# Batch 3's top-k moved behind the third layer norm of batches 0 and 1, one deviation moved ahead of three row scatters, and identity matmuls put into four waits of TensorE

## The chip, the cores and the metric

One core of one Trainium2 chip runs the kernel. The metric is the device time of the whole program in microseconds (us). The kernel before took 481.18 us, the median of 3 runs (475.88 to 481.41).

## What is computed

Four batches of 256 tokens with 256 features go through two gated layers; a context of 64 features gives attention-like scores. Cut to what matters here:

```python
x = x + tanh(g_xattn[0]) * adjacency(ctx, layernorm(x))   # top-k (76 of 256) of each row of q k^T
x = x + tanh(g_ffn[0])   * dense_ffn(layernorm(x))        # 4 experts, token t goes to expert t % 4
x = x + tanh(g_xattn[1]) * softmax(masked(q k^T * layernorm(x)))
x = x + tanh(g_ffn[1])   * routed_ffn(layernorm(x))       # 64 experts, 8 of them per token
```

The top-k of the first line finds, for every row of 256 similarities, the 76th largest, and sets what is smaller to zero.

## The kernel before

Everything is float32. A tile is 128 tokens, so a batch is two tiles and there are 8 tiles (`NT`). Each engine runs its own list of instructions, written out by hand, and engines meet only at semaphores; the order in each list is therefore the schedule.

**Top-k** (`keep_top(b, first, end)`, L970 to L990, on VectorE): 10 rounds, each of which takes the 8 largest of a row (`max`, L978) and strikes them out (`match_replace`, L982), for both tiles of a batch; round 10 needs no striking out. Then the adjacency is cut (L989). The rounds of batches 0, 1 and 2 come early in the list of VectorE. Those of batch 3 are in two pieces: rounds 1 to 4 (`FIRST_CUT = 4`) at L1123, ahead of `add_layer0(0)`, and rounds 5 to 10 at L1133, behind `statistics(3, 1)`, the statistics of the last layer norm of batches 0 and 1.

**What follows on VectorE**: `choose_experts(0)` and `(1)` pick 8 experts per token from the router's logits; `place_rows(0)` and `(1)` compute where in DRAM each token's row goes (`place_at`, L1090); `mix_adjacencies(3)` and `statistics(1, 3)` start batch 3's layer 0; then come the products of the dense layer (`up_times_silu`, L1023), the rest of the layers of batches 2 and 3, their `choose_experts` and `place_rows`, a count of rows per expert (L1157 to L1189) and `pick_weights` (L1111), 64 pairs of small instructions. Only behind these stand the copies for the routed experts (`copy_slots_t`, L1203).

**GpSimd** computes each layer norm's inverse deviation (`inverse_deviation(n, b)`, L437 and L439) and issues the indirect DMAs that scatter token rows of 320 floats to their experts' lists in DRAM (`place_rows(b, from, to)`, L470): 16 scatters per batch, 128 rows each, 64 in all. Both stand in one list: 4 scatters of batch 0, the deviation (1, 3), the other 12 scatters of batch 0 and 6 of batch 1, the deviation (2, 2), 2 scatters, (2, 3), 4 scatters, (3, 2), 4 scatters, (3, 3), and then the 32 scatters of batches 2 and 3.

**TensorE** transposes, projects, runs the dense layer (`expert_gate_up0`, L598; `expert_down0`, L587; `transpose_y0`, L609), transposes the normed rows for the router (L577), computes logits (L620) and ranks (L647, L648), and from L693 on works off the routed experts: transpose the rows, gate and up (L704), down (L713). Results go to 8 banks of PSUM, used in turn up to L682: fill number i goes to bank `i % N_BANKS` and waits until fill `i - N_BANKS` has been copied out (`begin`). From L693 on banks 0 to 5 are named directly, and the last stage (L759) sums into all 8.

**SyncE** loads the rows of the first routed experts as soon as all 64 scatters have landed (L366 to L369).

## Time and profile before

| | |
|---|---|
| time, median of 3 runs | 481.18 us (475.88 to 481.41) |
| the profiled execution: its time, its span | 477.24 us, 475.5 us |
| busy: TensorE matmul, VectorE, GpSimd, ScalarE | 297.3, 211.7, 209.2, 114.7 us |
| mean granted clock of TensorE | 0.821 of full |

All times below are us from the start of the span. The stages are: top-k of batches 0 to 2 up to about 77 us; layers 0 and 1 of batches 0 and 1 up to about 100 us; the row scatters with the layers of batches 2 and 3 beside them up to about 211 us; the routed experts up to about 432 us; the sum over each token's 8 picks up to the end. An idle time is shown in brackets behind a row with the engine that ended it; "issue" means that the profile shows nothing that the engine waited for.

### The profile page before, as it was taken

The numbers are of one execution on the slowest core, as the hardware profiler recorded it, in microseconds if no ns is written. First come the engines' busy times: TensorE is split into PE (matmuls) and PEld (weight loads), VectorE is DVE, ScalarE is ACT, GpSimd is POOL, SyncE is SP. The second block draws the span as 40 slices with busy tenths as digits, with TensorE's granted clock in tenths as the row PEclk, the third lists the DMA queues.
The fourth block names the chain that finished last, engine by engine and source line by source line (L and its number), as shares of the span: only waits on it lengthen the run. The fifth ranks groups of instructions, "written<-read, shape, count | busy, mean of one in ns | idle before, by whom it ended". The sixth has DMA issues, their size and how long they took to land.

```text
span 475.5 us, 5528 instructions
## 1 busy us (share of the span) xinstructions
PE 297.3 (63%) x1546; PEld 241.5 (51%) x1546; DVE 211.7 (45%) x925; ACT 114.7 (24%) x261; POOL 209.2 (44%) x252
## 2 busy tenths in 40 slices
PE   5894483144651421013897987888888878971697
PEld 2432382133541320013775876677776767850586
DVE  0999999993008652236232223222222323222153
ACT  2264433412024330000332222222222322320000
POOL 2720122107725577730455655464664555653000
PEclk9999996555955555555998899998999989997799
DMA  4999963403311233353567777675776766322992
GB/s 117 371 338 306 338 213 107 139 1 114 134 55 56 84 116 133 124 171 105 176 202 210 218 220 221 181 223 172 224 219 180 206 207 184 98 64 59 385 309 96
DMA packets 47374, 84.12 MB, mean 177 GB/s; under 512 B 10453, under 2 KB 28249, under 8 KB 46320
## 3 DMA queue, kind: packets, MB, share of 16 engines
q1 hardware_dynamic: 38128, 64.87, 44.0%
q0 software_dynamic: 9216, 18.90, 11.7%
q8 instruction: 13, 0.21, 0.2%
q14 instruction: 17, 0.14, 0.1%
HBM read 48.07 MB, written 39.85 MB: 185 GB/s over the span
## 4 chain that ended last, share of the span: by engine, by line
PE 51%; DVE 18%; issue 17%; ACT 4%; POOL 3%; another core or an unknown queue 3%; DMA 2%; SPq 0%; POOLq 0%; DVEq 0%; ACTq 0%
PE psum L704 18%; PE psum L713 12%; PE psum L759 6%; PE psum L693 4%; PE psum L598 3%; DVE work L982 3%; DVE top L978 3%; DVE xn L1111 2%; POOL expert_rows L470 2%; DVE stats L954 2%; PE psum L530 2%; PE psum L524 2%; PE psum L587 1%; DMA sim<-token_picks 1%
## 5 line engine op out<-in xcount | busy, mean ns | idle before, releaser
L493 POOL DMA_INDIRECT token_picks<-down_w,target x126 | 115.6, 918 | 108.2 <-ACT down_w L921 68.3
L704 PE MATMUL psum<-gu_w,wgu 128*96 128x192 f32 x504 | 100.1, 344 | 24.3 <-issue 12.9
L704 PEld LDWEIGHTS psum<-gu_w,wgu 128*96 128x96 f32 x504 | 81.6, 172 | 28.3 <-issue 14.0
L470 POOL DMA_INDIRECT expert_rows<-x_rows,place_at x64 | 62.5, 977 | 34.5 <-issue 34.5
L713 PE MATMUL psum<-proj_t,gu_w 96*96 96x256 f32 x252 | 67.5, 391 | 14.7 <-DVE gu_w L1208 11.8
L1208 DVE TENSOR_TENSOR gu_w<-gu_w,psum 96x192 f32<-96x192 f32 x63 | 22.0, 349 | 86.9 <-ACT gu_w L915 48.0
L915 ACT ACTIVATE gu_w<-psum 96x192 f32<-96x192 f32 x63 | 20.7, 328 | 154.8 <-PE psum L704 123.6
L713 PEld LDWEIGHTS psum<-proj_t,gu_w 96*96 96x96 f32 x252 | 40.9, 168 | 27.2 <-DVE gu_w L1208 15.2
L921 ACT COPY down_w<-psum 96x512 f32<-96x512 f32 x63 | 36.6, 580 | 43.4 <-PE psum L713 21.9
L1203 DVE COPY gu_w<-psum 128x384 f32<-128x384 f32 x63 | 34.4, 547 | 0.2 <-issue 0.2
L437 POOL TENSOR_TENSOR rstd<-var_eps,minus_half 128x2 f32<-128x2 f32 (+1 forms) x13 | 10.4, 802 | 53.0 <-DVE var_eps L960 52.6
L693 PE MATMUL psum<-ident,gu_w 96*128 96x96 f32 x108 | 14.3, 260 | 30.1 <-DMA gu_w<-expert_rows 30.1
L693 PEld LDWEIGHTS psum<-ident,gu_w 96*128 96x128 f32 x108 | 12.7, 150 | 34.6 <-DMA gu_w<-expert_rows 31.2
L598 PE MATMUL psum<-xn_t,gu_w 128*128 128x128 f32 x128 | 22.1, 328 | 8.6 <-issue 6.9
L978 DVE MAX8 top<-work 128x8 f32<-128x256 f32 x72 | 26.8, 413 | 0.0
L982 DVE MATCH_REPLACE8 work<-top,work 128x256 f32<-128x256 f32 x64 | 25.7, 408 | 0.0
L598 PEld LDWEIGHTS psum<-xn_t,gu_w 128*128 128x128 f32 x128 | 19.9, 237 | 10.8 <-issue 9.6
L577 PE MATMUL psum<-ident,x_rows 128*128 128x128 f32 x16 | 4.3, 428 | 28.8 <-ACT x_rows L816 28.8
L577 PEld LDWEIGHTS psum<-ident,x_rows 128*128 128x128 f32 x16 | 2.9, 217 | 30.0 <-issue 30.0
L530 PE MATMUL psum<-proj_t 64*128 64x256 f32 x32 | 14.7, 642 | 2.6 <-ACT proj_t L779 1.0
L1202 DVE COPY target<-gu_w 96x2 uint32<-96x2 uint32 x27 | 4.6, 170 | 26.0 <-PE psum L693 16.3
L1111 DVE SCALAR_TENSOR_TENSOR xn<-order,rw 128x64 f32<-128x64 f32 x64 | 10.5, 220 | 11.4 <-issue 11.2
(178 smaller groups left out, 394.7 us busy)
## 6 DMA issues: line engine op xcount, KB each, us to landing
expert_rows<-empty_rows SPq DMA_DIRECT2D x1, 15360.0 KB, 66.6
wgu<-in_L_ffn_w_gate_up SPq DMA_DIRECT2D x65, 192.0 KB
gu_w<-expert_rows SPq DMA_DIRECT2D x28, 240.0 KB
proj_t<-in_L_ffn_w_down SPq DMA_DIRECT2D x65, 96.0 KB
sim<-expert_rows SPq DMA_DIRECT2D x18, 240.0 KB
work<-expert_rows SPq DMA_DIRECT2D x18, 240.0 KB
gu_w<-in_L_ffn_gate_up_proj SPq DMA_DIRECT2D x4, 512.0 KB, 8.2
sim<-token_picks SPq DMA_DIRECT2D x2, 1024.0 KB, 5.6
```

The source lines that it names most:

```text
L470: pool.indirect_dma_start(rows_dram, bass.IndirectOffsetOnAxis(ap=place_at[:, t, k:k + 1], axis=0), x_rows[:, t, :], None).then_inc(placed ...
L493: pool.indirect_dma_start(picks_dram, bass.IndirectOffsetOnAxis(ap=target[0:SLOTS, e % T_RING, i:i + 1], axis=0), y_slots[0:SLOTS, n, i, : ...
L530: last = pe.matmul(bank(fill[b])[:, h * S:(h + 1) * S], proj_t[:, 2 * layer, t * P:(t + 1) * P], proj_t[:, 2 * layer + 1, b * S:(b + 1) * ...
L598: last = pe.matmul(bank(fill)[:, ic * TE:(ic + 1) * TE], gu_w[:, e, k, c:c + P], xn_t[:, k, half * HALF + e * TE:half * HALF + (e + 1) * T ...
L693: last = pe.transpose(psum[:, e % 2, k * CAP + i * SLOTS:k * CAP + (i + 1) * SLOTS], x_slots[n][0:SLOTS, i, k * P:(k + 1) * P], ident[0:SL ...
L704: last = pe.matmul(psum[0:I1, 2 + e % 2, part * CAP:(part + 1) * CAP], wgu[:, n, k, part * I1:(part + 1) * I1], x_slots_t[:, e % 2, k, :], ...
L713: last = pe.matmul(psum[0:SLOTS, 4 + e % 2, i * D:(i + 1) * D], h1_t[:, e % 2, i * SLOTS:(i + 1) * SLOTS], wd[:, n, :], start=True, stop=True)
L759: last = pe.matmul(psum[:, t, 0:D], diag[:, t % 2, k, :], picks[t % K_RING][:, k * D:(k + 1) * D], start=k == 0, stop=k == TOP_K_EXPERTS - 1)
L921: act.copy(y_slots[0:SLOTS, n].rearrange("p i d -> p (i d)"), psum[0:SLOTS, 4 + e % 2, 0:SUBS * D]).then_inc(y_ready, 1)
L978: dve.max(top8[:, t, r], (work if r else sim)[:, t]).then_inc(top8_ready, 1)
L982: dve.match_replace(work[:, t], top8[:, t, r], (work if r else sim)[:, t], REMOVED).then_inc(rest_ready, 1)
L1203: dve.tensor_copy(x_slots_t[:, e % 2].rearrange("p k n -> p (k n)"), psum[:, e % 2, 0:KC * CAP]).then_inc(xt_copied, 1)
```

## The change

Batch 3's top-k stands in one piece where its second part stood. The deviation (1, 3) stands behind one scatter instead of four. The banks used in turn are now 7 (`ROTATED`), and the eighth takes the results of `keep_clock(n)`, which issues n matmuls of the 128x128 identity with itself; nobody reads them. It is called with 40, 5, 16, 56 and 12 at five places of TensorE's list, the last behind a new wait for all row scatters.

```diff
+ROTATED = 7
-FIRST_CUT = 4
         def bank(i):
-            return psum[:, i % N_BANKS, :]
+            return psum[:, i % ROTATED, :]
...
-            place_rows(0, 0, 4)
+            place_rows(0, 0, 1)
             inverse_deviation(1, 3)
-            place_rows(0, 4, PICKS)
+            place_rows(0, 1, PICKS)
             place_rows(1, 0, 6)
             inverse_deviation(2, 2)
...
             def begin(i):
-                if i >= N_BANKS:
-                    emptied(pe, i - N_BANKS)
+                if i >= ROTATED:
+                    emptied(pe, i - ROTATED)
...
+            def keep_clock(n):
+                for _ in range(n):
+                    pe.matmul(psum[:, ROTATED, 0:P], ident[:], ident[:], start=True, stop=True)
...
             transpose_y0(1)
+            keep_clock(40)
             transpose_normed(F_XNT2, x_rows, x_rows_ready, 0)
+            keep_clock(5)
             transpose_normed(F_XNT2, x_rows, x_rows_ready, 1)
...
             transpose_adj(3)
+            keep_clock(16)
             transpose_normed(F_XNT, xn, xn_ready, 3)
...
             transpose_y0(3)
+            keep_clock(56)
             for b in (2, 3):
                 transpose_normed(F_XNT2, x_rows, x_rows_ready, b)
...
             total_over = load_over(pe)
+            for b in range(B):
+                pe.wait_ge(placed[b], 16 * HB * TOP_K_EXPERTS)
+            keep_clock(12)
...
             dve.wait_ge(pen_ready, NT)
-            keep_top(3, 0, FIRST_CUT)
             for b in (0, 1):
                 add_layer0(b)
...
                 statistics(3, b)
-            keep_top(3, FIRST_CUT, ROUNDS)
+            keep_top(3, 0, ROUNDS)
             choose_experts(0)
```

GpSimd's list around the moved deviation, of the kernel before (L437 and L439 are a deviation, L470 a scatter):

```order
L470 DMA expert_rows<-x_rows,place_at 65728x320 x4
L437 TENSOR_TENSOR rstd<-var_eps,minus_half 128x2
L439 TENSOR_TENSOR shift<-neg_mean,rstd 128x2
L470 DMA expert_rows<-x_rows,place_at 65728x320 x18
L437 TENSOR_TENSOR rstd<-var_eps,minus_half 128x2
L439 TENSOR_TENSOR shift<-neg_mean,rstd 128x2
```

and of the kernel after the change:

```order
L470 DMA expert_rows<-x_rows,place_at 65728x320
L437 TENSOR_TENSOR rstd<-var_eps,minus_half 128x2
L439 TENSOR_TENSOR shift<-neg_mean,rstd 128x2
L470 DMA expert_rows<-x_rows,place_at 65728x320 x21
L437 TENSOR_TENSOR rstd<-var_eps,minus_half 128x2
L439 TENSOR_TENSOR shift<-neg_mean,rstd 128x2
```

The first deviation, (1, 3), moved ahead of three scatters; 21 instead of 18 now stand between it and (2, 2).

VectorE's list where batch 3's top-k ends and the choice of experts begins, of the kernel before (the row of L960 ends `statistics(3, 1)`; the first row of L1064 begins `choose_experts(0)`):

```order
L960 TENSOR_SCALAR var_eps<-mv 128x2
L978 MAX top<-work 128x8 x2
L982 MATCH_REPLACE work<-top,work 128x256 x2
L978 MAX top<-work 128x8 x2
L982 MATCH_REPLACE work<-top,work 128x256 x2
...
L989 SCALAR_TENSOR_TENSOR adj<-sim,top,adj 128x256 x2
L1064 MAX l_top<-logits 128x8 x2
```

and of the kernel after, whose lines are 11 further down:

```order
L971 TENSOR_SCALAR var_eps<-mv 128x2
L989 MAX top<-sim 128x8 x2
L993 MATCH_REPLACE work<-top,sim 128x256 x2
L989 MAX top<-work 128x8 x2
L993 MATCH_REPLACE work<-top,work 128x256 x2
...
L1000 SCALAR_TENSOR_TENSOR adj<-sim,top,adj 128x256 x2
L1075 MAX l_top<-logits 128x8 x2
```

There it begins with round 1, which reads `sim`; before it began with round 5, which reads `work`. Rounds 1 to 4 are now between `statistics(3, 1)` and `choose_experts(0)`.

TensorE's list at the two ends of the dense layer of batches 2 and 3, as a difference:

```order
 L567 MATMUL psum<-ident,adj 128x128 x4
+L640 MATMUL psum<-ident 128x128 x16
 L577 MATMUL psum<-ident,xn 128x128 x4
...
 L609 MATMUL psum<-ident,y_t 128x128 x8
+L640 MATMUL psum<-ident 128x128 x56
 L577 MATMUL psum<-ident,x_rows 128x128 x4
```

The rows with L640 are the added identity matmuls, 16 ahead of the transposes of batch 3 and 56 ahead of those for the router of batch 2.

## Rows read from the trace of the kernel before

**Rows 1.** The page: busy time of each engine, and granted clock in 40 slices.

```profile
PE 297.3 (63%) x1546; PEld 241.5 (51%) x1546; DVE 211.7 (45%) x925; ACT 114.7 (24%) x261; POOL 209.2 (44%) x252
PEclk9999996555955555555998899998999989997799
```

**Rows 2.** The timeline of GpSimd, 60 to 230 us: start, duration, row.

```profile
105.88 1.24 POOL L470 DMA_INDIRECT expert_rows<-x_rows,place_at  x1 [12.85 <-issue]
107.42 0.96 POOL L470 DMA_INDIRECT expert_rows<-x_rows,place_at  x1 [0.30 <-issue]
...
110.95 0.74 POOL L437 TENSOR_TENSOR rstd<-var_eps,minus_half 128x2 f32<-128x2 f32 x1
111.77 0.20 POOL L439 TENSOR_TENSOR shift<-neg_mean,rstd 128x2 f32<-128x2 f32 x1
112.13 1.04 POOL L470 DMA_INDIRECT expert_rows<-x_rows,place_at  x1 [0.16 <-issue]
...
133.76 0.96 POOL L470 DMA_INDIRECT expert_rows<-x_rows,place_at  x1 [0.30 <-issue]
145.95 0.72 POOL L437 TENSOR_TENSOR rstd<-var_eps,minus_half 128x2 f32<-128x2 f32 x1 [11.22 <-DVE var_eps L960]
...
166.39 1.04 POOL L470 DMA_INDIRECT expert_rows<-x_rows,place_at  x1 [3.34 <-issue]
...
205.81 0.96 POOL L470 DMA_INDIRECT expert_rows<-x_rows,place_at  x1 [0.30 <-issue]
```

**Rows 3.** The timeline of VectorE, 60 to 222 us.

```profile
70.97 0.74 DVE L978 MAX8 top<-sim 128x8 f32<-128x256 f32 x2
...
76.41 0.40 DVE L982 MATCH_REPLACE8 work<-top,work 128x256 f32<-128x256 f32 x1
77.42 0.75 DVE L1014 SCALAR_TENSOR_TENSOR xs<-psum,tg,xs 128x512 f32<-128x512 f32 x1 [0.61 <-PE psum L609]
...
100.69 0.35 DVE L1064 MAX8 l_top<-logits 128x8 f32<-128x64 f32 x2
...
109.45 0.18 DVE L960 TENSOR_SCALAR var_eps<-mv 128x2 f32<-128x2 f32 x1
```

**Rows 4.** The timeline of TensorE's matmuls, 0 to 230 us.

```profile
67.33 0.63 PE L567 MATMUL psum<-ident,adj 128*128 128x128 f32 x4 [1.16 <-DVE adj L989]
...
90.94 1.09 PE L577 MATMUL psum<-ident,x_rows 128*128 128x128 f32 x4 [12.71 <-ACT x_rows L816]
...
121.39 1.95 PE L598 MATMUL psum<-xn_t,gu_w 128*128 128x128 f32 x16
124.02 1.13 PE L587 MATMUL psum<-h_t,down_w 128*128 128x128 f32 x8 [0.67 <-issue]
124.98 0.39 PE L598 MATMUL psum<-xn_t,gu_w 128*128 128x128 f32 x2
...
136.12 0.80 PE L598 MATMUL psum<-xn_t,gu_w 128*128 128x128 f32 x2 [0.33 <-issue]
...
142.62 1.97 PE L609 MATMUL psum<-ident,y_t 128*128 128x128 f32 x8 [0.70 <-ACT y_t L828]
158.14 1.09 PE L577 MATMUL psum<-ident,x_rows 128*128 128x128 f32 x4 [13.55 <-ACT x_rows L816]
159.96 1.97 PE L620 MATMUL psum<-router,xn_t 128*128 128x64 f32 x8 [0.74 <-ACT xn_t L821]
...
221.19 2.88 PE L704 MATMUL psum<-gu_w,wgu 128*96 128x192 f32 x8 [8.18 <-DVE gu_w L1203]
```

**Rows 5.** Matmul busy time (count), granted clock, DMA share, GB/s, by stretch.

```profile
72.00:79.00 7.00, 3.03 (x15) 0.67 0.31 86
79.00:88.00 9.00, 0.00 (x0) 0.50 0.74 215
117.00:125.00 8.00, 7.33 (x58) 0.89 0.34 123
```

**Rows 6.** The same for all engines: PE, PEld, DVE, ACT, POOL busy, then clock.

```profile
147.00:166.40 19.40, 4.90 (x28) 3.84 (x28) 13.72 (x66) 6.77 (x19) 12.87 (x17) 0.50 0.23 85
...
182.90:211.30 28.40, 0.00 (x0) 0.00 (x0) 4.92 (x37) 0.00 (x0) 18.29 (x19) 0.50 0.38 134
211.30:219.30 8.00, 1.64 (x8) 1.22 (x8) 7.79 (x103) 0.00 (x0) 0.00 (x0) 0.50 0.87 242
```

## Prediction

> **What bounds the kernel now.** I read first the busy times and the clock: TensorE's matmuls fill 63% of the span, and its clock is at full speed early and from about 225 us on, at about half in between [rows 1]. So the routed experts (225 to 430 us) are TensorE's, and the change issues nothing in them; what it can do is start them earlier or later. I read next the timeline of GpSimd, because it paces the stretch ahead of them: 64 row scatters of one kind, each 0.96 us with 0.30 us before the next, 1.27 us apiece, from 105.88 us to 206.8 us [rows 2]. 64 x 1.27 is 81.3 us of these 100.9; five deviations take about 1.1 us each; the rest is two waits, 11.22 us ahead of the deviation (2, 2) at 145.95 and 3.34 us ahead of batch 2's scatters at 166.39 [rows 2]. GpSimd's waits are therefore what a reader is to look at: the first is for VectorE's `var_eps` of batch 2, which ends a chain through the dense layer on TensorE; the second is for batch 2's places. From 166.39 us on 32 scatters follow without a wait.
>
> Behind the last scatter VectorE is late too. Between 182.9 and 211.3 us it ran 37 instructions in 28.4 us, though they need 4.92 us, and right behind, 103 in 8 us [rows 6]. While many scatters run, VectorE's instructions come out one by one with nothing waited for; when they are over it catches up. TensorE shows the same: 16 matmuls of L598 took 1.95 us at 121.39, and the next 16, from 124.98 to 136.92, took 11.9 us [rows 4]. That stall begins 19.1 us after the first scatter (105.88) and ends 2.2 us after the last one of the run of 22 (133.76 + 0.96) [rows 2, 4]. I call it the scatter stall. What makes it I can't read from the trace; where it falls is what decides this change.
>
> **The change, part by part.**
>
> Top-k. Rounds 1 to 4 ran from 70.97 to 76.81 us, 5.84 us, and then VectorE still waited 0.61 us for TensorE's transposes of `y_t` at 77.42 [rows 3]. Taking the rounds out there gives nothing: the same transposes end the wait, which is now about 6.4 us. Putting them behind `statistics(3, 1)` delays all that follows by 5.84 us: `choose_experts(0)` goes from 100.69 to 106.5, the first scatter from 105.88 to 111.7, and `var_eps` of (1, 3) from 109.63 (109.45 + 0.18) to 115.5 [rows 2, 3]. The logits of batches 0 and 1 were there before 100.69, so nothing else is late with them. Price: +5.84 us on this chain.
>
> The deviation (1, 3). Before, GpSimd came to it at 110.95, when its four scatters were over, 1.3 us after `var_eps` was there. Now one scatter ends at about 113.0 and GpSimd waits till 115.5; the pair L437, L439 starts at about 115.6 instead of 110.95, +4.6 us. So 1.2 us of the 5.84 come back. The next scatter moves from 112.13 to 116.7, also +4.6 us [rows 2].
>
> The 21 scatters. They end at 116.7 + 21 x 1.27 = 143.4 us, where 18 ended at 134.7 and GpSimd then waited 11.22 us. The deviation (2, 2) can thus start at 143.4 at the earliest, 2.5 us before its 145.95 of now [rows 2]. The wait of 11.22 us is gone if `var_eps` of batch 2 is there by then.
>
> Is it? The chain from the deviation (1, 3) to it took 35.0 us (110.95 to 145.95), of which the stall is about 10 (11.9 less 1.95) [rows 2, 4]. It starts at 115.6 now. Bounds: without any stall it ends at 115.6 + 25 = 140.6, and GpSimd's 143.4 is what counts: -2.5 us. With the matmuls held until 2.2 us after the last of the 21 scatters (145.6), and the 9.0 us from 136.92 to 145.95 behind that, it ends at 154.6: +8.7 us. Between them I go by when the stall begins. The first scatter now stands alone, 3.7 us ahead of the run, so I count 19.1 us from 116.7 and get 135.8. TensorE's second 16 matmuls of L598, at 124.98 before, come at 129.6 and are over at 131.5; the down products and the 8 transposes of `y_t` follow in about 4 us. They just escape, and I take -2.5 us.
>
> What the stall hits instead is what stands in its way between 135.8 and about 155, since GpSimd no longer rests: VectorE's instructions for the layers of batches 2 and 3. Under the stall one came per 0.77 us (37 in 28.4 us) [rows 6]. Before they ran in GpSimd's loosest stretch, 145.95 to 166.39. Lower bound 0 (GpSimd waits for them itself, and in its waits the stall drains). Upper bound: 20 instructions in the 15 us up to 155 at 0.77 instead of 0.29 us (19.4 / 66), some 9.6 us, of which GpSimd's lead of about 2.5 us hides some: +6. I take +1.5 us, nearer the lower end, because from 147 to 166.4 us, with ten scatters among them, VectorE got 66 instructions done in 19.4 us, 13.72 of them busy [rows 6].
>
> Identity matmuls. Each is a matmul of the kind of L577: at half clock 8 take 1.97 us, at full 8 take 1.13 (about 0.22 and 0.11 us more for one more) [rows 4]. 40 of them after 78.6 us take at most 8.9 us and end by 87.5, ahead of 90.94: hidden by VectorE. What they warm (transposes and logits of batches 0 and 1) ends before VectorE comes to it, the more so with the top-k in between: 0. The 5 fit into 2.3 us. The 16 run from about 110.4 to 114 and batch 3's rows come at 117.8: hidden. The 12 stand behind all scatters, take 2.7 us at most, and TensorE waits there for VectorE until 221.19 us anyway [rows 4]: 0. The 56 stand behind `transpose_y0(3)`, in a wait of 13.55 us before the transposes at 158.14 [rows 4]: 12.4 us at half clock, 6.3 at full, hidden if they aren't stalled. Stalled as L598 was, 0.74 us each (11.9 / 16), they would fill the wait and more: 56 x 0.74 is 41 us. From 135.8 on some 26 would go by 155 and the other 30 by 161.6, about when the rows are due. I take 0, with +3 us as the upper bound.
>
> Their use: batch 2's 4 transposes and 8 logit matmuls stand on the path, 1.09 and 1.97 us at half clock; at full, 4 took 0.63 and 8 took 1.13 [rows 4], so at best -1.3 us. But the clock was at half by 79 to 88 us though TensorE had worked until about 78 [rows 5], and here it would be idle for some 10 us between the 56 and the transposes. I take 0 of 0 to -1.3. The Trainium skill, "TensorE: Matmul & The Clock Gate", in its part on the HAM clock gate, says that activity releases the throttle and idling brings it back. By it padding pays only if it reaches the useful work; the trace agrees in that 0.89 of the clock was granted in 117 to 125 us, in dense work, and 0.50 in the idle stretch. By the rule with padding that reaches, the sum would be lower by 1.3 us.
>
> The rotation over 7 banks lets a fill wait for the one 7 back. The nearest case in the dense layer is `down` of the last expert waiting for `y_t`'s copy of the first, long done: 0.
>
> Sum: -2.5 + 1.5 = -1.0 us at 166.39, and the 32 scatters, the load and VectorE's catching up shift with it. 477.24 - 1.0 = 476.2 us for a profiled execution. The median of the runs shown is 3.9 us above the profiled one: 480.2, rounded to 480 us.
>
> **Rivals.**
>
> The stall hits the dense layer again (chance 0.15). Against me: the stall may begin by the count of instructions, not of scatters, and the chain moved by the same 4.6 us as the run. For me: three scatters fewer ahead. It then lasts till 145.6 and +8.7 us reach the end: 489.9 us. It decides if the stall begins before about 131 us. This is the case on the other side.
>
> The top-k's delay simply passes on (0.15). If the stall costs the same 10 us as before, `var_eps` of batch 2 comes at 150.6, +4.6 us: 485.8 us. The identity matmuls do nothing.
>
> Clock and stall both go my way (0.20). GpSimd's -2.5, the warm router -1.3, and VectorE, 1.3 us earlier in each of two routers relative to the scatters, gets 2.6 us more of its `pick_weights` done before the stall, of which 103 instructions remained for 8 us after it [rows 6]: 480.2 - 1.5 - 1.3 - 2.6 = 474.8 us. With fewer stalls in the experts too it could pass 471.
>
> My own case has 0.50, with 475 to 485 as its own range.
>
> **How the numbers follow.** Two per cent, about what a measurement of this kernel can tell from no change, is 9.6 us: 471.6 and 490.8. Faster: a good third of the third rival (0.07), and what I can't see of how the experts' own stalls fall, 0.10: 0.17. Slower: less than half of the first rival (0.06) and as much for a heavier stall of VectorE or the 56: 0.12. Within: 0.71. Range 471 to 488.
>
> **What would show it.** Right: the first scatter at about 111.7 us; the deviation (1, 3) at about 115.6; no wait, or under 2 us, ahead of (2, 2), at about 143.5; L598's 64 matmuls over by 132 us; batch 2's first scatter at 165 to 167; clock 0.5 at its transposes. Wrong: gaps inside L598 as now; (2, 2) later than 147; the 56 identity matmuls spread over more than 15 us and the transposes behind them late; VectorE's instructions one by one between 144 and 155 us; full clock at batch 2's router.

## The result, and the profile after

The changed kernel took 486.66 us (median of ten runs, 484.06 to 492.36) against 479.16 us before (ten runs, 475.88 to 481.41): a ratio of 1.0157, with a 95% interval of 1.0118 to 1.0195. It is slower by 7.5 us, where 480.0 was forecast. The median lies inside the stated range of 471 to 488, but the time rose where a small gain was forecast. One of the ten, 492.36, ran at a lower granted clock (0.77, the others 0.84 to 0.87) and is not in the ratio. The profiled execution took 488.68 us, with a span of 486.9 us, against 477.24 and 475.5 before.

The page of the changed kernel shows the new work: 258 more matmul instructions than the 1546 of [rows 1], and a clock that is higher in the first half.

```profile
PE 333.4 (68%) x1804; PEld 276.0 (57%) x1804; DVE 211.3 (43%) x925; ACT 114.3 (23%) x261; POOL 209.3 (43%) x252
...
PEclk9999997867956955556899989979998989975699
...
L640 PE MATMUL psum<-ident 128*128 128x128 f32 x258 | 38.0, 321 | 25.6 <-DMA expert_rows<-x_rows,place_at 25.6
```

All 258 belong to L640, the identity matmuls. The change calls for 129 of them (40 + 5 + 16 + 56 + 12), so each is two instructions.

GpSimd's timeline in the changed kernel answers to [rows 2]; the last number in brackets is the idle time ahead of the row.

```profile
111.77 1.24 POOL L470 DMA_INDIRECT expert_rows<-x_rows,place_at  x1 [18.59 <-issue]
115.59 0.77 POOL L437 TENSOR_TENSOR rstd<-var_eps,minus_half 128x2 f32<-128x2 f32 x1 [2.58 <-DVE var_eps L971]
...
116.79 1.04 POOL L470 DMA_INDIRECT expert_rows<-x_rows,place_at  x1 [0.16 <-issue]
...
142.21 0.96 POOL L470 DMA_INDIRECT expert_rows<-x_rows,place_at  x1 [0.30 <-issue]
154.00 0.72 POOL L437 TENSOR_TENSOR rstd<-var_eps,minus_half 128x2 f32<-128x2 f32 x1 [10.82 <-DVE var_eps L971]
...
173.29 1.04 POOL L470 DMA_INDIRECT expert_rows<-x_rows,place_at  x1 [2.19 <-issue]
```

The wait ahead of the deviation (2, 2) is still there, 10.82 us where it was 11.22, and (2, 2) comes at 154.00 instead of 145.95: +8.05 us. Batch 2's first scatter is at 173.29 instead of 166.39, +6.90 us, so 1.15 us of the 8.05 came back in between. From there the difference stays: the last scatter is at 212.74 (+6.93), the first gate/up matmul at 228.19 (+7.00).

TensorE's timeline, against [rows 4]:

```profile
117.90 0.63 PE L577 MATMUL psum<-ident,xn 128*128 128x128 f32 x4 [1.82 <-ACT xn L827]
119.27 3.84 PE L598 MATMUL psum<-xn_t,gu_w 128*128 128x128 f32 x32 [0.73 <-ACT xn_t L832]
122.94 1.06 PE L587 MATMUL psum<-h_t,down_w 128*128 128x128 f32 x8
123.83 1.95 PE L598 MATMUL psum<-xn_t,gu_w 128*128 128x128 f32 x16
125.83 1.13 PE L587 MATMUL psum<-h_t,down_w 128*128 128x128 f32 x8
126.80 0.85 PE L598 MATMUL psum<-xn_t,gu_w 128*128 128x128 f32 x5
128.09 0.59 PE L598 MATMUL psum<-xn_t,gu_w 128*128 128x128 f32 x3 [0.45 <-issue]
130.22 0.50 PE L598 MATMUL psum<-xn_t,gu_w 128*128 128x128 f32 x3 [1.54 <-issue]
...
144.85 2.05 PE L587 MATMUL psum<-h_t,down_w 128*128 128x128 f32 x8 [9.79 <-issue]
...
150.66 1.97 PE L609 MATMUL psum<-ident,y_t 128*128 128x128 f32 x8 [0.70 <-ACT y_t L839]
152.43 14.19 PE L640 MATMUL psum<-ident 128*128 128x128 f32 x112
166.45 0.60 PE L577 MATMUL psum<-ident,x_rows 128*128 128x128 f32 x4
167.79 1.10 PE L620 MATMUL psum<-router,xn_t 128*128 128x64 f32 x8 [0.74 <-issue]
```

The dense layer runs faster at first (its first 32 matmuls took 3.84 us, where they took 5.60 before) and still falls apart from 127.65 us on, in the last 16 matmuls of L598, as before. The profile shows nothing that these matmuls wait for ("issue"). It comes back at 144.85 us, 1.7 us after the last scatter (142.21 + 0.96). What the stall held back then takes to 154.00 us. The 56 identity matmuls ran in one piece, 112 instructions in 14.19 us, and right behind them the 4 transposes took 0.60 us, the 8 logit matmuls 1.10 us, against 1.09 and 1.97 before. The windows of TensorE (busy time, count, granted clock) in the changed kernel show why:

```profile
113.00:117.00 4.00, 3.09 (x21) 0.79 0.13 43
117.00:119.20 2.20, 0.63 (x4) 1.00 0.20 75
...
152.00:156.00 4.00, 4.00 (x22) 0.55 0.02 6
156.00:160.00 4.00, 4.00 (x39) 1.00 0.22 82
...
166.40:169.00 2.60, 1.76 (x14) 1.00 0.34 126
```

The clock was full (1.00) at both places: at batch 3's transposes (117.90), behind the 16 identities, and at batch 2's (166.45), behind the 56. Before, it was 0.50 at both.

### The profile page after: what moved, and what is told of

Same layout as the page of the kernel before. It is cut to its first block, busy times and chain, and to the rows that moved or that the text cites. A ratio compares the mean times of both kernels' runs of the same rounds, so it can differ in the third digit from the quotient of the medians.

```text
span 486.9 us, 6046 instructions
## 1 busy us (share of the span) xinstructions
PE 333.4 (68%) x1804; PEld 276.0 (57%) x1804; DVE 211.3 (43%) x925; ACT 114.3 (23%) x261; POOL 209.3 (43%) x252
## 4 chain that ended last, share of the span: by engine, by line
PE 46%; DVE 25%; issue 13%; another core or an unknown queue 7%; ACT 4%; DMA 2%; POOL 1%; SPq 0%; DVEq 0%; POOLq 0%; ACTq 0%
PE psum L715 16%; PE psum L724 11%; PE psum L770 6%; DVE work L993 4%; DVE top L989 4%; PE psum L704 4%; DVE xn L1122 2%; DVE stats L965 2%; PE psum L530 2%; PE psum L598 2%; PE psum L524 2%; PE psum L587 1%; DMA sim<-token_picks 1%; DVE gu_w L1218 1%
## 5 line engine op out<-in xcount | busy, mean ns | idle before, releaser
L715 PE MATMUL psum<-gu_w,wgu 128*96 128x192 f32 x504 | 101.6, 348 | 21.8 <-issue 12.2
L724 PE MATMUL psum<-proj_t,gu_w 96*96 96x256 f32 x252 | 68.9, 397 | 16.8 <-DVE gu_w L1218 14.1
L470 POOL DMA_INDIRECT expert_rows<-x_rows,place_at x64 | 62.5, 977 | 39.1 <-issue 39.1
L640 PE MATMUL psum<-ident 128*128 128x128 f32 x258 | 38.0, 321 | 25.6 <-DMA expert_rows<-x_rows,place_at 25.6
L640 PEld LDWEIGHTS psum<-ident 128*128 128x128 f32 x258 | 37.8, 237 | 26.7 <-issue 26.7
L437 POOL TENSOR_TENSOR rstd<-var_eps,minus_half 128x2 f32<-128x2 f32 (+1 forms) x13 | 10.4, 804 | 56.2 <-DVE var_eps L971 55.8
L598 PE MATMUL psum<-xn_t,gu_w 128*128 128x128 f32 x128 | 19.1, 299 | 5.8 <-issue 4.0
L598 PEld LDWEIGHTS psum<-xn_t,gu_w 128*128 128x128 f32 x128 | 17.1, 210 | 7.6 <-issue 6.6
L587 PE MATMUL psum<-h_t,down_w 128*128 128x128 f32 x64 | 10.6, 318 | 11.3 <-issue 9.8
L770 PE MATMUL psum<-sim,xn_t 128*128 128x256 f32 x32 | 10.2, 489 | 10.3 <-DMA sim<-token_picks 10.3
L587 PEld LDWEIGHTS psum<-h_t,down_w 128*128 128x128 f32 x64 | 9.4, 226 | 12.2 <-issue 10.9
L530 PEld LDWEIGHTS psum<-proj_t 64*128 64x128 f32 x32 | 10.2, 329 | 9.9 <-ACT proj_t L790 2.6
```

What stands on the lines that cost most here:

```text
L470: pool.indirect_dma_start(rows_dram, bass.IndirectOffsetOnAxis(ap=place_at[:, t, k:k + 1], axis=0), x_rows[:, t, :], None).then_inc(placed ...
L530: last = pe.matmul(bank(fill[b])[:, h * S:(h + 1) * S], proj_t[:, 2 * layer, t * P:(t + 1) * P], proj_t[:, 2 * layer + 1, b * S:(b + 1) * ...
L598: last = pe.matmul(bank(fill)[:, ic * TE:(ic + 1) * TE], gu_w[:, e, k, c:c + P], xn_t[:, k, half * HALF + e * TE:half * HALF + (e + 1) * T ...
L640: pe.matmul(psum[:, ROTATED, 0:P], ident[:], ident[:], start=True, stop=True)
L715: last = pe.matmul(psum[0:I1, 2 + e % 2, part * CAP:(part + 1) * CAP], wgu[:, n, k, part * I1:(part + 1) * I1], x_slots_t[:, e % 2, k, :], ...
L724: last = pe.matmul(psum[0:SLOTS, 4 + e % 2, i * D:(i + 1) * D], h1_t[:, e % 2, i * SLOTS:(i + 1) * SLOTS], wd[:, n, :], start=True, stop=True)
```

## The experiments

The table puts the events of all runs side by side. All numbers but the ratio are starts in the timelines of the profiled executions, in us: the first row scatter, the deviations (1, 3) and (2, 2), the first scatter of batch 2, the last scatter, the first gate/up matmul. The count of scatters is that between (1, 3) and (2, 2). Ratios are against the kernel before on the same chip. The profiles come from several chips: in kernels that are alike up to the first scatter it starts between 105.88 and 106.45, so differences of half a us and less between rows carry no reading.

| kernel | scatters | first | (1, 3) | (2, 2) | batch 2 | last | gate/up | ratio, 95% interval |
|---|---|---|---|---|---|---|---|---|
| before | 18 | 105.88 | 110.95 | 145.95 | 166.39 | 205.81 | 221.19 | 1 |
| changed | 21 | 111.77 | 115.59 | 154.00 | 173.29 | 212.74 | 228.19 | 1.0157, 1.0118 to 1.0195 |
| no identities | 21 | 111.91 | 115.73 | 154.05 | 174.48 | 213.84 | 229.10 | 1.0216, 1.0148 to 1.0284 |
| top-k only | 18 | 111.79 | 116.84 | 151.76 | 172.19 | 211.50 | 226.78 | 1.0113, 1.0071 to 1.0155 |
| deviation only | 21 | 106.23 | 110.05 | 148.43 | 168.87 | 208.30 | 223.76 | 1.0067, 1.0030 to 1.0104 |
| top-k split again | 21 | 106.45 | 110.28 | 149.38 | 168.79 | 208.18 | 224.04 | 1.0032, 0.9985 to 1.0080 |
| one first, 18 after | 18 | 105.89 | 109.70 | 144.88 | 166.04 | 205.31 | 224.06 | 1.0078, 1.0048 to 1.0109 |
| none beside | 0 | 106.11 | 111.15 | 131.68 | 171.91 | 211.13 | 229.92 | 1.0154, 1.0094 to 1.0214 |
| fourteen ahead | 10 | 106.16 | 111.23 | 133.79 | 161.38 | 200.72 | 220.08 | 0.9938, 0.9908 to 0.9968 |
| pick early | 18 | 105.93 | 110.97 | 148.42 | 168.86 | 208.23 | 219.40 | 0.9943, 0.9906 to 0.9980 |
| fourteen, picks moved | 10 | 106.11 | 111.18 | 133.67 | 161.37 | 200.67 | 216.29 | 0.9856, 0.9799 to 0.9914 |
| twelve, picks moved | 8 | 106.21 | 111.27 | 132.72 | 162.86 | 202.24 | 217.83 | 0.9925, 0.9896 to 0.9954 |
| fourteen, a third pick moved | 10 | 106.36 | 111.41 | 133.98 | 161.66 | 206.48 | 213.41 | 0.9770, 0.9723 to 0.9816 |
| twelve more (one run) | 21 | 111.79 | 115.61 | 155.26 | 174.41 | 213.82 | 230.11 | - |
| plain thirty-two (one run) | 18 | 105.88 | 110.95 | 146.78 | 167.23 | 206.68 | 222.56 | - |
| short pause | 10 | 105.90 | 110.96 | 133.49 | 161.19 | 203.50 | 212.68 | 0.9811, 0.9736 to 0.9886 |
| longer pause | 10 | 106.36 | 111.41 | 134.27 | 161.92 | 205.57 | 212.52 | 0.9779, 0.9722 to 0.9836 |

### The parts of the change, one by one

**No identities** (the changed kernel without its five calls):

```diff
-            keep_clock(40)
-            keep_clock(5)
-            keep_clock(16)
-            keep_clock(56)
-            keep_clock(12)
```

> The changed kernel without its identity matmuls (the other edits, the rotation over 7 banks and the wait for all scatters stay). Theory S (the scatter stall lasts until about 2 us after the last scatter ahead of the deviation (2, 2), whatever TensorE does): (2, 2) again at about 154 us, no warm router, 487 to 488 us against 479 before. Rival I (the identity matmuls' instructions bring the stall forward): the stall begins later than 128 us and the dense layer partly escapes, (2, 2) before 150 us, 483 us or less.

Up to (2, 2) nothing changes (154.05 against 154.00): the identities cost nothing on the path, and warming the dense layer brings nothing either: (2, 2) comes when the stall is over and what it held back is done. Behind it, batch 2's first scatter comes 20.43 us after (2, 2) instead of 19.29. That is the clock in batch 2's router, 0.50 in this kernel and 1.00 with the 56: 1.1 us gained. In the medians this can't be seen; the intervals of the two ratios overlap.

**Top-k only** (the kernel before, with batch 3's top-k in one piece):

```diff
-            keep_top(3, 0, FIRST_CUT)
...
-            keep_top(3, FIRST_CUT, ROUNDS)
+            keep_top(3, 0, ROUNDS)
```

> The kernel before with only batch 3's top-k in one piece behind statistics(3, 1). Theory S: the run of scatters and the dense layer shift together by 5.84 us, (2, 2) at 151.8 us, 485 us. Rival P (part of the delay is absorbed in GpSimd's wait of 11.2 us ahead of (2, 2)): (2, 2) earlier than 149 us, 482 us or less.

All later events shift alike: +5.91 at the first scatter, +5.89 at (1, 3), +5.81 at (2, 2), +5.69 at the last scatter. The ratio says about 5.4 us.

**Deviation only** (the kernel before, with (1, 3) behind one scatter):

```diff
-            place_rows(0, 0, 4)
+            place_rows(0, 0, 1)
             inverse_deviation(1, 3)
-            place_rows(0, 4, PICKS)
+            place_rows(0, 1, PICKS)
```

> The kernel before with only the deviation (1, 3) behind one scatter instead of four. The dense layer starts 1.2 us earlier, but 21 scatters instead of 18 follow and end at about 137.6 instead of 134.7. Theory S: the stall ends with them, (2, 2) comes 2.9 us later at 148.8 us, 482 us. Rival E (the stall costs a fixed 10 us): (2, 2) 1.2 us earlier at 144.7 us, 478 us.

(1, 3) is 0.90 us earlier, (2, 2) is 2.48 us later. Three more scatters in the run are 3.81 us (3 x 1.27), less 0.87 us for the earlier start of the run (111.25 against 112.13 us): +2.9 us by this sum, of which 2.5 were measured.

**Top-k split again** (the changed kernel with 4 of the rounds back in their old place):

```diff
+            keep_top(3, 0, 4)
...
-            keep_top(3, 0, ROUNDS)
+            keep_top(3, 4, ROUNDS)
```

> The changed kernel with batch 3's top-k in two pieces as before; deviation and identity matmuls stay. Theory S: as the deviation alone less 1.3 us for the warm router, 480 to 481 us. Rival I: later than the deviation alone, 484 us or more. If the top-k's place alone carried the loss: 478 us.

Batch 2's first scatter is 4.5 us ahead of the changed kernel's, the first gate/up matmul 4.15 us, less than the 5.8 us of the top-k by itself. The difference is there at the first scatter already (5.32 us earlier, not 5.9), and (2, 2) is 0.95 us later than in "deviation only". I have no reading for it. The last scatter sums up the parts: +5.69 (top-k), +2.49 (deviation), about -1.1 (identities) give 7.1 against the 6.93 of the changed kernel.

**One first, 18 after** (the kernel before, (1, 3) behind one scatter, but no more scatters between it and (2, 2)):

```diff
-            place_rows(0, 0, 4)
+            place_rows(0, 0, 1)
             inverse_deviation(1, 3)
-            place_rows(0, 4, PICKS)
-            place_rows(1, 0, 6)
+            place_rows(0, 1, 16)
+            place_rows(1, 0, 3)
             inverse_deviation(2, 2)
```

(three fewer ahead of each of the later deviations too, and three at the end)

> The kernel before with the deviation (1,3) behind one scatter, but still 18 scatters between it and (2,2) (19 ahead in all instead of 22): the deviation's move without the three scatters that it adds to the run. Theory (count of instructions sets the stall's begin, the run's last scatter its end): (1,3) at 107.1 to 110.1 as in the run of that edit alone; if VectorE's variance is what it waits for, at 110.05, 0.9 us earlier than before, and the run of 18 ends 0.9 earlier, (2,2) at 144.6 to 145.2 against 145.95 before and 148.43 with 21 behind; ratio 0.995 to 1.0. Rival (an earlier deviation brings more instructions beside the scatters and so a longer stall even so): (2,2) at 146 or later, ratio above 1.0.

(2, 2) comes at 144.88, 1.07 us earlier than before and 3.55 us earlier than with 21: so the loss in the deviation's move is the three scatters that it puts into the run. The first gate/up matmul nevertheless comes 2.87 us later, and the ratio is 1.0078, which the theory as I wrote it did not say. The windows (VectorE is the third busy time) show where it went. "One first, 18 after":

```profile
166.00:205.30 39.30, 4.30 (x32) 2.87 (x31) 8.80 (x49) 3.73 (x8) 29.81 (x31) 0.50 0.35 129
205.30:224.10 18.80, 1.62 (x9) 1.25 (x9) 12.07 (x142) 0.00 (x0) 0.96 (x1) 0.50 0.54 149
```

and the kernel before:

```profile
166.40:205.80 39.40, 4.97 (x33) 3.53 (x33) 12.76 (x79) 3.73 (x8) 29.95 (x31) 0.50 0.34 125
205.80:221.20 15.40, 1.65 (x9) 1.23 (x9) 9.42 (x112) 0.00 (x0) 0.96 (x1) 0.50 0.62 181
```

The three scatters put at the end close the gap of 3.34 us ahead of batch 2's run [rows 2]. Scatters now follow one another from 162.16 us on, the stall comes sooner, and 30 more of VectorE's instructions (142 against 112) are left for after the last scatter: 3.4 us.

### What the stall is

**None beside** (the kernel before, with (2, 2) straight behind the first four scatters and (1, 3)):

```diff
             inverse_deviation(1, 3)
-            place_rows(0, 4, PICKS)
-            place_rows(1, 0, 6)
             inverse_deviation(2, 2)
```

(the later deviations behind 2, 4 and 4 more scatters, as before, all others behind them)

> The kernel before with the 18 scatters that ran beside the dense layer of batches 2 and 3 moved behind the deviation (2, 2); only the first 4 stay ahead. Theory S (the scatters make the stall): TensorE's last 16 matmuls of L598 in about 2 us, (2, 2) at 135 to 137 us instead of 146; but 60 scatters still follow, so the last one ends at about 216 us and the time is 486 to 488 us. Rival C (the stall comes with the place in TensorE's list, code loading for one): the 16 matmuls take some 12 us as before and (2, 2) comes after 144 us.

TensorE's timeline and then GpSimd's, "none beside":

```profile
124.38 1.95 PE L598 MATMUL psum<-xn_t,gu_w 128*128 128x128 f32 x16
126.16 1.95 PE L587 MATMUL psum<-h_t,down_w 128*128 128x128 f32 x16
```

```profile
131.68 0.70 POOL L437 TENSOR_TENSOR rstd<-var_eps,minus_half 128x2 f32<-128x2 f32 x1 [19.51 <-DVE var_eps L960]
```

Without scatters beside it the dense layer has no gap at all, and (2, 2) comes 14.3 us earlier, some 3 us earlier even than expected. So the scatters make the stall, and not the place in TensorE's list. It doesn't pay: the 28 scatters that remain delay batch 2's first one to 171.91.

**Twelve more** (the changed kernel, with 12 more identities just ahead of the dense layer; one run, 490.23 us):

```diff
+                keep_clock(12)
             emptied(pe, F_XNT[3])
```

> The changed kernel with 12 more identity matmuls (24 instructions of TensorE) between batch 3's transposes and the dense layer. Rival N (the stall begins after so many TensorE instructions of the run): the first gap inside L598 comes some 24 instructions earlier in the list, in the third expert's gate and up (L598's second burst of 16). Theory S by time: the first gap at about 128 us as in the changed kernel, and TensorE, 2.7 us behind, has done correspondingly less. Both give (2, 2) at about 154 to 156 us.

**Pick early** (the kernel before, `pick_weights` of batches 0 and 1, 64 VectorE instructions in the trace, moved from the end to the start of the dense layer):

```diff
             router_weights(1)
+            pick_weights(0)
+            filled(F_XNT[3])
+            pick_weights(1)
...
-            for b in range(B):
+            for b in (2, 3):
                 pick_weights(b)
```

> The kernel before with pick_weights of batches 0 and 1 moved into VectorE's wait ahead of the dense layer's products. Theory T (behind the last scatter VectorE's list is what the experts wait for, 8 us in before): 64 of its 128 instructions are gone, 4.7 us less, 473 to 475 us. Rival: VectorE's instructions beside the scatters bring the stall forward or the products wait, (2, 2) later than 146 us and the gain is under 2 us.

Both had a part. (2, 2) comes 2.5 us later, as the rival said, and the last scatter 2.4 us later. But only 55 instructions of VectorE are left behind it instead of 112, and the gate/up matmuls start 1.8 us earlier. The gain is 2.2 us in the medians, where 4.7 was expected.

**Plain thirty-two** (the kernel before, with 32 more VectorE instructions in that place, plain ones without an accumulator, whose result nobody reads; one run, 485.62 us):

```diff
             router_weights(1)
+            filled(F_XNT[3])
+            for n in range(32):
+                dve.tensor_scalar(picked[:, n // 8, n % 8], order[:, n // 8], 1.0, None, ALU.mult)
```

> The kernel before with 32 more VectorE instructions (128x64 copies with no accumulator) ahead of the dense layer's second half, where the kernel with the picks moved early had 32 pick_weights (64 rows in the trace). Theory A (the stall begins by the instructions of all engines together, an accumulator read not counted apart): the first gap inside L598 after 54 to 58 matmuls, as with the picks. Theory B (it begins by rows of the trace, accumulator reads counted): after 60 to 65. Rival C (only accumulating instructions or TensorE's count): after 69 to 73, as in all others. The time is 1 to 3 us above before.

Where does the first gap fall? TensorE's timeline of "twelve more":

```profile
118.39 4.47 PE L640 MATMUL psum<-ident 128*128 128x128 f32 x24
122.70 3.74 PE L598 MATMUL psum<-xn_t,gu_w 128*128 128x128 f32 x32
127.41 1.13 PE L587 MATMUL psum<-h_t,down_w 128*128 128x128 f32 x8 [0.97 <-issue]
128.37 1.58 PE L598 MATMUL psum<-xn_t,gu_w 128*128 128x128 f32 x11
130.39 0.37 PE L598 MATMUL psum<-xn_t,gu_w 128*128 128x128 f32 x1 [0.44 <-issue]
```

and of "plain thirty-two":

```profile
120.32 1.06 PE L587 MATMUL psum<-h_t,down_w 128*128 128x128 f32 x8
121.22 1.39 PE L598 MATMUL psum<-xn_t,gu_w 128*128 128x128 f32 x11
123.60 0.27 PE L598 MATMUL psum<-xn_t,gu_w 128*128 128x128 f32 x1 [0.99 <-issue]
```

From batch 3's four transposes to the first gap inside L598, TensorE ran 70 matmul rows before (4, 32, 8, 16, 8 and 2) and 73 in the changed kernel; 79 in "twelve more", 24 of them identities, so that the gap moved to an earlier matmul of the layer, as rival N said; 54 in "pick early" and 55 in "plain thirty-two", as theory A said, where B wanted 60 to 65 and C 69 to 73. Now all engines together, from the start of the unbroken run of scatters (the one behind (1, 3)) to that gap, with the counts of TensorE's matmuls, its weight loads, VectorE, ScalarE and GpSimd in brackets. Before:

```profile
112.13:125.37 13.24, 10.72 (x70) 10.00 (x70) 0.84 (x2) 3.66 (x7) 10.19 (x11) 0.75 0.32 118
```

"Plain thirty-two":

```profile
112.13:122.61 10.48, 8.64 (x55) 8.08 (x55) 3.99 (x33) 3.27 (x6) 8.04 (x9) 0.70 0.31 112
```

The changed kernel:

```profile
116.79:127.65 10.86, 8.96 (x73) 8.27 (x73) 1.59 (x7) 3.67 (x7) 8.42 (x9) 1.00 0.33 120
```

The sums are 160, 158 and 169 instructions, in 13.2, 10.5 and 10.9 us. "Pick early" has 185 rows, of which 30 are accumulator reads: 155 without them. The other kernels that stall here and whose sum I took have 158 to 169 (top-k only 161, deviation only 164, no identities 169), and "twelve more" 181, the one that fits worst. The time varies by a third and TensorE's own count goes from 54 to 79; the sum over all engines stays near 160.

This number belongs to one place and one engine. TensorE is not the first to be held. ScalarE in the kernel before, and then in "none beside":

```profile
120.58 0.38 ACT L836 ACTIVATE silu<-psum 128x256 f32<-128x256 f32 x1 [3.02 <-PE psum L598]
128.40 0.61 ACT L828 COPY y_t<-psum 128x128 f32<-128x128 f32 x2 [7.44 <-remote]
```

```profile
121.90 0.62 ACT L828 COPY y_t<-psum 128x128 f32<-128x128 f32 x2 [1.40 <-PE psum L587]
```

That copy reads L587's result. In "none beside" it starts 1.10 us after that L587 does (120.80), in the kernel before 7.9 us after it (120.50). So ScalarE is held from about 121.6 us on, almost 4 us ahead of TensorE's first gap inside L598 at 125.37. (Ahead of an L587 TensorE has a gap earlier too, 0.67 us at 124.02 before and 0.97 us at 127.41 in "twelve more"; the sums up to those are 137 and 139.) The sum up to ScalarE's last instruction in time and up to the first one that is late is 90 and 109 in the kernel before, 83 and 112 in the changed one, 103 and 114 in "deviation only", 98 and 134 in "twelve more", 66 and 113 in "plain thirty-two", 68 and 106 in "pick early" without its accumulator reads. (When it was due is estimated from "none beside", in "twelve more" from the changed kernel.) One number between 103 and 106 would fit all of these, and one time would not: before, ScalarE was in time 8.5 us after the start of the run, and in the changed kernel it was late after 7.3 us.

In the run of scatters behind (2, 2) the sums up to VectorE's first unexplained gap are smaller than 160 too: 136 before, from 166.39 to 182.91 us, and 116 with a third pick moved (below), from 151.38 to 159.24 us; 131 and 98 without the accumulator reads.

So it is shown that the scatters make the stall, that its onset in the dense layer does not go by time alone or by TensorE's count, and that instructions of VectorE and of TensorE both bring it forward in TensorE's list. That it is one count over all engines is a fit to these kernels and not shown by itself. Loading of the program is unlikely as its cause: of the instruction packets that the profile records, none runs from 109 to 146 us in the kernel before and none from 115 to 152 us in the changed one; the next ones start at 146.47 and 152.03 us, after the stall. What is being used up, and whether it is something of the kernel or of the recording of its instructions, no run here tells: every time in this document is of an execution that was recorded. That 185 recorded rows in "pick early" did as much as 158 in "plain thirty-two" speaks against the mere number of records, no more.

### Using it

**Fourteen ahead** (the kernel before, with 14 instead of 22 scatters ahead of (2, 2)):

```diff
             inverse_deviation(1, 3)
-            place_rows(0, 4, PICKS)
-            place_rows(1, 0, 6)
+            place_rows(0, 4, 14)
             inverse_deviation(2, 2)
```

(the later deviations behind 2, 4 and 4 more scatters, as before)

> The kernel before with 14 scatters instead of 22 ahead of (2, 2), the other 18 of batches 0 and 1 behind it. Theory S: the run ends at about 124 us, the stall is over by 126, (2, 2) at 136 to 138 us; 50 scatters and three deviations follow without a wait and end at 203 to 205 us instead of 206.8: 475 to 477 us. If the number of scatters in all behind (2, 2) outweighs: 479 or more.

TensorE's gaps begin at the same place (after 69 matmuls) and are over almost at once, at 126.66 us, since the run is over at 124.85. (2, 2) is 12.2 us earlier (133.79, where 136 to 138 was expected), the last scatter 5.1 us. But the gate/up matmuls start only 1.1 us earlier: behind the last scatter VectorE had 141 instructions left, where it had 112.

**Fourteen, picks moved** (the same, and the picks of batches 0 and 1 in VectorE's wait ahead of batch 2's top-k):

```diff
+            pick_weights(0)
+            pick_weights(1)
             for b in (2, 3):
                 choose_experts(b)
...
-            for b in range(B):
+            for b in (2, 3):
                 pick_weights(b)
```

> The kernel before with 14 scatters ahead of the deviation (2,2) instead of 22, and batches 0's and 1's pick_weights (32 VectorE instructions of about 0.07 us) moved from the end of VectorE's list to just ahead of choose_experts(2), where VectorE waited 3.15 us at 150.25 in the run with 14 ahead. Theory (the stall begins by the number of instructions that run beside back-to-back scatters, and what it delays is worked off after the last scatter): the front half stays as in the run with 14 ahead ((2,2) at about 133.8, last scatter at about 201), VectorE's tail behind the last scatter is 32 instructions shorter, so the first gate/up matmul is 2.0 to 2.6 us earlier than its 220.1, and the time about 477 in that run's measure (ratio about 0.989). Rival (the tail is set by the latency of the gate/up weights' transfer or by scatters landing, not by VectorE): no change to the run with 14 ahead, ratio about 0.994.

GpSimd's part is the same to 0.1 us, and the gate/up matmuls start 3.8 us earlier: 82 instructions were left instead of 141. I had put 32 instructions into the estimate; the trace has 59 fewer, since each pick shows as two. So the tail is VectorE's: the rival, a tail set by transfers or landings, would have left the start where it was.

**Twelve, picks moved** (12 scatters ahead of (2, 2), picks moved as above):

```diff
-            place_rows(0, 4, 14)
+            place_rows(0, 4, 12)
```

> As the kernel with 14 scatters ahead and the picks moved, but with 12 ahead of (2,2). Theory: the run of scatters ends about 2.5 us earlier (121.4 + 1), short of the 70th matmul instruction, so no stall at all ahead of (2,2), which runs at 131.6 to 132.2 instead of 133.8; batch 2's first scatter and the last one come up to 2 us earlier; ratio 0.983 to 0.989. Rival (a stall of the same length comes whatever the number, as a matter of time since the first scatter): (2,2) stays at 133.8 and the ratio at that of the kernel with 14.

TensorE has no gap in the dense layer, as expected, and (2, 2) comes 0.95 us earlier, at 132.72 where 131.6 to 132.2 was expected. The stall is not wholly absent: ScalarE's first copy of y_t starts 2.51 us after its L587, where it was 1.10 in "none beside". But two more scatters stand behind it: 2.54 - 0.95 is 1.6 us, and batch 2's first scatter is 1.5 us later. The ratio, 0.9925, missed the expected 0.983 to 0.989. Fewer ahead isn't better; the scatters have to go somewhere.

**Fourteen, a third pick moved** (as "fourteen, picks moved", with batch 2's as well):

```diff
+            choose_experts(2)
+            place_rows(2)
+            router_weights(2)
+            pick_weights(2)
+            choose_experts(3)
+            place_rows(3)
```

> As the kernel with 14 scatters ahead and the picks of batches 0 and 1 moved, and also router_weights(2) and pick_weights(2) between batch 2's and batch 3's top-k. Theory: these 20 more instructions are out of the tail behind the last scatter (another 1.2 to 1.5 us), but they run beside batch 2's scatters and batch 3's exponential must come after VectorE's wait for batch 2's, so up to 1.5 us of delay of the last scatter stands against it: ratio between 0.983 and 0.991. Rival (more instructions beside the scatters bring the stall on before batch 3's rank matmuls): last scatter 3 us or more later, ratio above 0.993.

This is the fastest kernel: 472.27 us against 482.48 before on the same chip, 10.2 us less. The rival was right about the last scatter (206.48, 5.8 us later than without the third pick) and wrong about the time; the theory was wrong about the last scatter, and its range for the ratio (0.983 to 0.991) was missed too, on the good side. VectorE's picks ran into a stall that began at about 159 us, batch 3's places came late, and GpSimd had to rest:

```profile
180.68 0.96 POOL L470 DMA_INDIRECT expert_rows<-x_rows,place_at  x1 [0.30 <-issue]
187.43 0.96 POOL L470 DMA_INDIRECT expert_rows<-x_rows,place_at  x1 [5.79 <-issue]
```

The windows of this kernel, over the first run, from there to the last scatter, and behind it:

```profile
161.70:185.00 23.30, 1.38 (x23) 1.25 (x23) 2.35 (x16) 3.46 (x7) 15.37 (x16) 0.50 0.33 120
185.00:206.50 21.50, 1.62 (x2) 0.50 (x2) 10.14 (x72) 0.00 (x0) 14.50 (x16) 0.50 0.29 107
206.50:213.40 6.90, 1.60 (x8) 1.22 (x8) 0.62 (x2) 0.00 (x0) 0.94 (x1) 0.50 0.56 159
```

The rest let VectorE catch up: 72 of VectorE's instructions were done beside the last 16 scatters, and 2 were left for after the last one. "Fourteen, picks moved", without the rest, in the same two stretches:

```profile
161.40:200.70 39.30, 1.62 (x2) 0.50 (x2) 6.32 (x33) 1.01 (x1) 29.84 (x32) 0.50 0.35 129
200.70:216.30 15.60, 1.81 (x9) 1.23 (x9) 7.58 (x82) 0.00 (x0) 0.94 (x1) 0.50 0.59 170
```

The tail between last scatter and first gate/up matmul is 6.9 us instead of 15.6. The 5.8 us that GpSimd rests cost less than the 8.7 us that VectorE no longer needs behind it.

**Short pause** and **longer pause** test that directly: "fourteen, picks moved" with one or two instructions of GpSimd between batch 2's and batch 3's scatters (their results equal what is in the buffers, and nobody reads them):

```diff
-            for b in range(2, B):
-                place_rows(b, 0, PICKS)
+            place_rows(2, 0, PICKS)
+            pool.tensor_scalar(pen_b[:], mask_b8[:], MASKED, None, ALU.mult)
+            pool.tensor_scalar(pen_s[:], mask_s8[:], MASKED, None, ALU.mult)
+            place_rows(3, 0, PICKS)
```

(the second of the two instructions in "longer pause" alone)

> The kernel with 14 scatters ahead and the picks of batches 0 and 1 moved (gate/up at 216.3, ratio 0.986), with one tensor_scalar of GpSimd on 128x1024 (2.77 us in the trace of before) between batch 2's and batch 3's scatters; its result equals what is in the buffer and is no longer read. Theory (a pause longer than the 1.5 to 2.2 us after which the stall ends starts the count anew): last scatter at 203.5 to 204.5, about 3 us later, but only 2 to 30 VectorE instructions left behind it instead of 82, so the first gate/up matmul is at 210.5 to 214; ratio 0.970 to 0.980. Rival (a pause only gives VectorE as much time as it lasts, or GpSimd's busy time counts as scatters): 40 or more instructions left, gate/up at 215 to 219.5, ratio 0.984 or above.

> The same with a second instruction (128x512, 1.50 us in the trace of before), so about 4.3 us of other work. Theory: nothing more is won over the short pause, so the first gate/up matmul and the time are 1.0 to 1.6 us later than with it. Rival (the longer the pause, the more VectorE gets done): gate/up earlier than with the short pause, and the ratio lower.

VectorE beside the last 16 scatters and behind them, "longer pause":

```profile
186.52:205.57 19.05, 1.62 (x2) 0.50 (x2) 9.56 (x77) 0.00 (x0) 14.48 (x15) 0.50 0.33 120
205.57:212.52 6.95, 1.61 (x8) 1.21 (x8) 2.20 (x18) 0.00 (x0) 0.96 (x1) 0.50 0.59 179
```

Other work on GpSimd serves as well as idling. The gate/up matmuls start 3.6 and 3.8 us earlier than without a pause, though the last scatter is 2.8 and 4.9 us later. The short pause (3.1 us between scatters) left 52 instructions behind, more than the theory's 30, and the longer one (4.7 us) left 18; so 3.1 us don't clear the stall wholly, and there the rival was nearer. The gate/up matmuls start at the same time in both (0.16 us apart), which is neither the 1.0 to 1.6 us later of the theory nor a clear gain as the rival had it, and the times (474.82 and 473.28 us against 484.81 before) can't be told apart. The best ratio remains 0.977, of the kernel with a third pick moved; "longer pause" is within its interval.

## Why the prediction was wrong, point by point

- **Top-k, +5.84 us: right.** Alone it gave +5.91 at the first scatter and passed on whole.
- **The deviation at 115.6 and the next scatter at 116.7: right** (115.59, 116.79). So was the end of the 21 scatters, 143.4 (143.17).
- **Where the stall begins: this step failed.** The prediction counted 19.1 us of time from the start of the run, and let the last 16 matmuls of L598 "just escape", with -2.5 us at (2, 2). They were caught at 127.65 us, 10.9 us after the start of the run and ahead of the 131 us that the prediction gave as the point that decides, and (2, 2) moved by +8.05 us. A fixed time was the wrong measure: the onset moved with the work done beside the scatters, and the dense layer's had moved with the run. The prediction's own remark "against me" was the reading to build on.
- **The upper bound, 154.6 us: right**, 154.00. It was worked out from when the stall ends (2.2 us after the run's last scatter; 1.7 us here) plus 9.0 us of work behind that. With the stall inside the dense layer, (2, 2) depends on the end of the run, so 3 more scatters cost most of their 3.8 us (3.55 at (2, 2) between "deviation only" and "one first, 18 after"). The first rival held in its mechanism. It gave 489.9 us, since it passed all of +8.7 on; +7.0 us arrived. It also stood, like the forecast, on the 481.18 us of three runs; from the 479.16 of ten it would have been 487.9, and the forecast's own -1.0 would have been 478.2. That the median came within the range is luck: the sum inside it had the wrong sign.
- **VectorE's layers of batches 2 and 3, +1.5 us: not there.** From 154.00 to 173.29 us VectorE did 68 instructions in 14.68 us of work, like the 66 in 13.72 us of [rows 6]; GpSimd rested ahead of them just as before:

```profile
154.00:173.30 19.30, 15.46 (x133) 14.62 (x132) 14.68 (x68) 6.30 (x18) 13.78 (x19) 0.94 0.23 85
...
218.30:226.60 8.30, 3.06 (x20) 2.88 (x19) 8.16 (x109) 0.00 (x0) 0.00 (x0) 0.71 0.79 228
```

- **The identities: hidden, as said, but mis-sized.** Each is two instructions, so the 56 took 14.19 us, where 6.3 to 12.4 was forecast. They began at 152.43 us and filled the wait to the end; batch 2's transposes came 12.45 us after (2, 2), where they came 12.18 us after it without identities (154.05 to 166.23): at most 0.3 us lost.
- **The clock at batch 2's router, 0: wrong.** Because the 56 filled the wait, no idle stretch was left behind them. The clock was 1.00 and 1.15 us came back, near the bound of 1.3. The Trainium skill, "TensorE: Matmul & The Clock Gate", in its part on the HAM clock gate, says that the clock is throttled by default and that activity releases it. The trace agrees: with no idle stretch between the 56 and the transposes the clock was 1.00 there, and without the 56 it was 0.50. What was wrong was the length that I had given the 56.
- **The tail behind the last scatter shifts with it: right** for the change (15.45 us against 15.38). The second window above shows 109 instructions worked off there, as the 103 of [rows 6].

The sum with the measured terms: +8.05 at (2, 2), -1.15 behind it, +0.1 up to the gate/up matmuls, is +7.0 us; the medians say +7.5. In the profiled executions the stretch from the first gate/up matmul to the end took another 4.4 us more (258.7 against 254.3); the medians don't show this, and I have no cause for it.

## What to carry to other kernels

Where a long unbroken series on one engine slows all the others after a while, find out from the trace what the onset goes with, time or the work that the others do beside it. Here it was not time: moving series and victim together avoided nothing, and each scatter added to the series cost nearly its full length. Shorten or break the series beside critical work, and look at the work left over behind it, for that decides whether the gain arrives. Filler kept a waiting engine at full clock here because it lasted until the useful work began, and that was luck, since its number of instructions was twice what had been reckoned: count them in a trace first.

## What the runs showed of the hardware

- Beside back-to-back indirect scatters on GpSimd (0.96 us each, 0.30 us between them) ScalarE, TensorE and VectorE come to issue with gaps that nothing in the profile explains. In the dense layer ScalarE was held first, after about 105 instructions of all engines together (an estimate from the bounds of six kernels), and TensorE after 155 to 169, once 181; in the later run of scatters VectorE was held after 116 and 136. TensorE's single gaps inside L598 were 0.2 to 2.2 us. They ended about 2 us after the last scatter of the run (2.2, 1.7 and 1.8 us), and with no scatters beside the same work there were none.
- A pause in the scatters relieves it, whether GpSimd idles or computes: VectorE did 33 instructions beside an unbroken series of 32 scatters, and 53, 77 and 72 beside the last 16 of them behind pauses of 3.1, 4.7 and 5.8 us.
- A 128x128 f32 matmul by the identity with no transpose shows as two matmul instructions and two weight loads (258 for 129), while the transposes of L577 show as one each (4 for 4).
